# Second router's logits from the normalised rows and the memory's loads instead of from the normalised sums

### What is the reference?

```
x = x + 0.5 * ffn(layernorm(x))
x = x + attn(layernorm(x))
x = x + 0.5 * ffn(layernorm(x))

attn(x): gate  = sigmoid(x @ Wg + bg);  que = sigmoid(x @ Wq + bq)
         store = (x @ Wv) * gate * scale            # scale = sqrt(1 - 0.95)
         mem   = smear(store, 0.95)                 # y[t] = 0.95 * y[t-1] + store[t], along a sequence
         load  = mem * que * scale
         return load @ Wo
ffn(x):  logits  = x @ router_w.T                   # 32 experts
         probs   = softmax(logits);  e = argmax(probs);  p = max(probs)
         w_q     = clip(round(weight / 0.5), -1, 1)
         return p * (x @ (w_q * scale[:, None] * expert_masks[e]).T)
```

### Which lines change?

The logits of the second layer are linear in the sums x + attn. With m the router less its column mean, and since the layer norm's scale does not change which logit is largest, the kernel now forms, for each row, (normalised attention input · m) × standard deviation + load · (Wo m), which is the logits of the row before its scaling by the second layer norm. `memory_router` computes Wo m once in layer 1 (from a transposed Wo that is loaded in addition), `split_router` splits m into two f32r parts. On TensorE each group gets six f32r products of its transposed rows (`logits_of_x`), two FP32 products of its loads (`logits_of_memory`), one copy on ScalarE and four transposes to rows (`memory_logits_by_token`). The transposes of the normalised sums and the old logits are gone. On VectorE two operations per group join the two parts; softmax's exponentials and weights are taken once for all groups instead of once per group. The order of the queues changes with it, and constants' semaphores are merged.

```diff
+            def split_router():
+                dve.tensor_scalar(r_hi[:, :, E:2 * E], rT[:, :, :], 0.0, None, ALU.mult)
+                dve.tensor_scalar(r_lo[:, :, E:2 * E], rT[:, :, :], 0.0, None, ALU.mult)
+                dve.tensor_copy(r_hi[:, :, 0:E], r_mid[:, :, :]).then_inc(r_split, 1)
...
+                dve.memset(r_mem[:, :, 0:E], 0.0)
+                dve.wait_ge(r_mem_full, 1)
+                dve.tensor_scalar(r_mem[:, :, E:2 * E], R_MEM, GATE, None, ALU.mult).then_inc(r_mem_done, 1)
...
             def choose(L, g):
                 n = L * GROUPS + g
-                lg = LG[L][g].rearrange("p (j e) -> p j e", j=J)
                 dve.wait_ge(lg_ready, n + 1)
-                dve.tensor_reduce(top[:, tiles(g)], lg, AX.X, ALU.max).then_inc(top_done, 1)
+                if L == 0:
+                    lg = LG[g].rearrange("p (j e) -> p j e", j=J)
+                else:
+                    lg = lgx
+                    dve.wait_ge(std_done, g + 1)
+                    dve.tensor_tensor(lg[:, :, :], LG2[:, :, 0, :], std_mem[:, g, :].unsqueeze(2).to_broadcast([P, J, E]),
+                                      ALU.mult).then_inc(lgx_done, 1)
+                    dve.wait_ge(lgx_done, 2 * g + 1)
+                    dve.tensor_tensor(lg[:, :, :], lg[:, :, :], LG2[:, :, 1, :], ALU.add).then_inc(lgx_done, 1)
+                    dve.wait_ge(lgx_done, 2 * g + 2)
+                dve.tensor_reduce(top[:, tiles(g)], lg[:, :, :], AX.X, ALU.max).then_inc(top_done, 1)
...
# GpSimd's queue, second layer
-            for i in range(GROUPS + 3):
+            for i in range(GROUPS + 2):
                 if i + 2 < GROUPS:
                     inv_std("A", i + 2, QA + i + 2)
-                if i == 3:
-                    scatter(1, 0)
+                if 0 <= i - 2 < GROUPS:
+                    scatter(1, i - 2)
                 if 0 <= i - 1 < GROUPS:
                     inv_std("F", GROUPS + i - 1, GROUPS + i - 1)
-                if i > 3:
-                    scatter(1, i - 3)
...
# VectorE's queue, second layer
-            for i in range(GROUPS + 3):
+            for i in range(GROUPS + 2):
                 if i + 2 < GROUPS:
                     add_and_norm_mem(i + 2)
                 if i < GROUPS:
                     memory(i, 0)
+                if 0 <= i - 2 < GROUPS:
+                    number(1, i - 2)
                 if i + 1 < GROUPS:
                     low_mem(i + 1)
-                if i == 3:
-                    number(1, 0)
-                    top_weights_group(0)
                 if i + 2 < GROUPS:
                     norm_bias("A", i + 2, 2 * GROUPS + i + 2)
+                    std_of_mem(i + 2)
                 if i < GROUPS:
                     memory(i, 1)
                 if 0 <= i - 1 < GROUPS:
                     add_mem_and_norm(i - 1)
-                if i > 3:
-                    number(1, i - 3)
-                    top_weights_group(i - 3)
-                if 0 <= i - 1 < GROUPS:
+                    choose(1, i - 1)
                     norm_bias("F", GROUPS + i - 1, GROUPS + i - 1)
-                if 0 <= i - 2 < GROUPS:
-                    choose(1, i - 2)
+            scale_logits(1)
             too_many(1)
             set_flag(1)
+            top_weights(1)
...
# TensorE
+            def memory_router():
+                pe.wait_ge(wo_in, 16)
+                pe.wait_ge(lt_out, GROUPS)
+                for c in range(KC):
+                    for k in range(KC):
+                        ins = pe.matmul(R_MEM[:, c, :], wo_T_in[:, k, c * P:(c + 1) * P], r_mid[:, k, :],
+                                        start=(k == 0), stop=(k == KC - 1))
+                ins.then_inc(r_mem_full, 1)
+
+            def logits_of_x(g):
+
+                pe.wait_ge(r_split, 2)
+                if g > 0:
+                    pe.wait_ge(x2_done, 2 * g)
+                for a, (rx, xx) in enumerate(((r_hi, xa_hi), (r_lo, xa_hi), (r_hi, xa_lo))):
+                    for k in range(KC):
+                        pe.matmul(LT2, rx[:, k, :], xx[:, g % 2, k, :], start=(k == 0 and a == 0), stop=False)
+
+            def logits_of_memory(g):
+                pe.wait_ge(r_mem_done, 1)
+                pe.wait_ge(ld_done, KC * (g + 1))
+                for c in range(KC):
+                    ins = pe.matmul(LT2, r_mem[:, c, :], load[:, g % 2, c, :], start=False, stop=(c == KC - 1))
+                ins.then_inc(lt_full, 1)
+
+            def memory_logits_by_token(g):
+                pe.wait_ge(lt_out, GROUPS + g + 1)
+                pe.wait_ge(pos_done, GROUPS + g)
+                pe.wait_ge(low_f_done, 1)
                 for j in range(J):
-                    pe.wait_ge(xt_out, XT_FFN[1][g] + j // 2 + 1)
-                    for k in range(KC):
-                        ins = pe.matmul(LG[1][g][:, j * E:(j + 1) * E], xfT[:, k, j * P:(j + 1) * P], rT[:, k, :],
-                                        start=(k == 0), stop=(k == KC - 1))
+                    ins = pe.transpose(RT[:, 2 * j * E:2 * (j + 1) * E], ltT[:, g % 2, j * P:(j + 1) * P],
+                                       ident[0:2 * E, 0:2 * E])
                 ins.then_inc(lg_ready, 1)
...
             transpose_mem(0)
-            for i in range(GROUPS + 2):
+            for i in range(GROUPS + 1):
                 if i < GROUPS:
                     project(i, 0)
+                if i >= 1:
+                    logits_of_x(i - 1)
+                if i >= 2:
+                    ranks_before(1, i - 2)
+                    ranks(1, i - 2)
                 if i + 1 < GROUPS:
                     transpose_mem(i + 1)
-                if i == 3:
-                    ranks_before(1, 0)
-                    ranks(1, 0)
                 if i < GROUPS:
                     project(i, 1)
-                if 0 <= i - 1 < GROUPS:
+                if i >= 1:
+                    logits_of_memory(i - 1)
                     out_project(i - 1)
-                if i >= GROUPS:
-                    ranks_before(1, i - 3)
-                    ranks(1, i - 3)
-                if i >= 2:
-                    transpose_ffn(1, i - 2)
-                    logits(i - 2)
+                    memory_logits_by_token(i - 1)
             ranks_before(1, GROUPS - 1)
             ranks(1, GROUPS - 1)
```

More of the change, by code:

```diff
@@ L26, with macaron_block @@
 ATT_TURN = 12
-def macaron_block(nc, x, att_w, bias, weight_T, scale, masks_T, router_T, out):
+def macaron_block(nc, x, att_w, wo_T, bias, weight_T, scale, masks_T, router_T, out):
     B, S, D = x.shape
@@ L86, in macaron_block @@
         xt = sb("xt", [P, TILES, D])
-        xfT = sb("xfT", [P, KC, GT])
+        ltT = sb("ltT", [2 * E, 2, GT])
+        wo_T_in = sb("wo_T_in", [P, KC, D])
+        r_hi = sb("r_hi", [P, KC, 2 * E], F32R)
+        r_lo = sb("r_lo", [P, KC, 2 * E], F32R)
+        r_mem = sb("r_mem", [P, KC, 2 * E])
+        std_mem = sb("std_mem", [P, GROUPS, J])
+        lgx = sb("lgx", [P, J, E])
         xa_hi = sb("xa_hi", [P, 2, KC, GT], F32R)
@@ L156, in macaron_block @@
         LT = [PJ[1], PJ[0]]
[L159 to L164, removed]
+        LG = [O[g % 2][:, 0:J * E] for g in range(GROUPS)]
+        LG2 = RT[:, 0:2 * J * E].rearrange("p (j h e) -> p j h e", j=J, h=2)
+        RK = [PJ[2][:, 0:J * E], RT[:, 2 * J * E:3 * J * E]]
+        CN = RT[:, 3 * J * E:3 * J * E + E]
+        LOW = RT[:, 3 * J * E + E:3 * J * E + E + 1]
+        R_MEM = PJ[1][:, 0:KC * E].rearrange("p (k e) -> p k e", k=KC)
+        LT2 = O[1][0:2 * E, :]
         x_in = sems(*[f"x_in{g}" for g in range(GROUPS)])
@@ L169, in macaron_block @@
         lt_full, lt_out = sems("lt_full", "lt_out")
+        wo_in, r_split, r_mem_full, r_mem_done, std_done, lgx_done = sems("wo_in", "r_split", "r_mem_full", "r_mem_done", "std_done",
+                                                                          "lgx_done")
         w_in, r_in, b_in, scale_in, att_in = sems("w_in", "r_in", "b_in", "scale_in", "att_in")
         mask_in = sems(*[f"mask_in{c}" for c in range(CHUNKS)])
-        fill_done, filled = sems("fill_done", "filled")
-        iota_done, ident_done, ones_f_done, below_done = sems("iota_done", "ident_done", "ones_f_done", "below_done")
-        ones_done, consts_done, neg_half_done = sems("ones_done", "consts_done", "neg_half_done")
+        filled = sem("filled")
+        pool_const, dve_const = sems("pool_const", "dve_const")
+        ONES_F, NEG_HALF, IDENT, IOTA, BELOW = 1, 2, 3, 4, 5
+        ZEROS, ONES, DECAYS, EXPERT, PREFER = 1, 2, 3, 4, 5
         bias_ready, low_done, quant_done = sems("bias_ready", "low_done", "quant_done")
@@ L197, in macaron_block @@
                                                   "T", "xT", "w", "y", "yout", "back", "taken")} for L in range(2)]
-        F, A = [("F", False)] * 2, [("A", True)] * 2
+        A = [("A", True)] * 2
         uses = GROUPS * [("X", False)] * 2 + [("E", True)] * PAIRS + A
         XT_EXP = [2 * GROUPS, 0]
```

(126 more changed lines are left out.)

### What does the profiler show before the change?

The page is one execution under the profiler, slowest core; times in us unless marked ns, Lnnn a source line. Parts: engine busy times, 40 slices in busy tenths (PEclk is TensorE's granted clock), DMA queues, the critical chain, the costliest instruction groups (busy, mean ns, idle before and its releaser), DMA issues.

```text
span 248.7 us, 2941 instructions
## 1 busy us (share of the span) xinstructions
PE 153.0 (61%) x910; PEld 123.5 (50%) x910; DVE 160.7 (65%) x419; ACT 89.0 (36%) x150; POOL 77.8 (31%) x85
## 2 busy tenths in 40 slices
PE   4967630039999100899999999978405999900000
PEld 3532120039898100588888888866304999800000
DVE  6685387977889617599987877783502588813332
ACT  2562399934336001366456234245001243200000
POOL 1413767100000068780101015337540000017771
PEclk9997775555999855579999999996555699985555
DMA  6999999498995523320000001103229498534674
GB/s 196 336 428 357 423 423 426 182 304 299 270 306 173 171 65 86 89 81 20 0 4 0 0 0 45 42 1 109 74 83 342 137 294 280 177 114 136 194 216 131
DMA packets 26753, 43.62 MB, mean 175 GB/s; under 512 B 2288, under 2 KB 22896, under 8 KB 25072
## 3 DMA queue, kind: packets, MB, share of 16 engines
q1 hardware_dynamic: 23664, 35.04, 39.8%
q0 software_dynamic: 3072, 8.39, 10.9%
HBM read 24.55 MB, written 18.87 MB: 175 GB/s over the span
## 4 chain that ended last, share of the span: by engine, by line
PE 53%; issue 14%; DMA 10%; DVE 9%; POOL 8%; ACT 4%; POOLq 1%; SPq 0%; DVEq 0%; ACTq 0%
PE O L980 14%; PE XT L967 6%; POOL ring L336 6%; PE O L1040 6%; PE PV L1027 5%; PE PQ L1027 5%; PE PG L1027 4%; DMA ring<-results_by_expert,row 2%; PE PV L894 2%; PE XT L886 2%; DMA rows_by_expert<-xf,row 2%; PE PG L894 2%; DMA results_by_expert<-xf 2%; POOL rows_by_expert L332 2%; PE XT L862 2%
## 5 line engine op out<-in xcount | busy, mean ns | idle before, releaser
L336 POOL DMA_INDIRECT ring<-results_by_expert,row x32 | 32.4, 1014 | 92.1 <-issue 92.1
L967 PE MATMUL XT<-ident,ring 128*128 128x128 f32 x128 | 22.6, 310 | 29.4 <-DMA ring<-rows_by_expert 18.4
L980 PE MATMUL O<-w_exp,xs_hi 128*128 128x256 f32 x128 | 37.9, 326 | 2.3 <-DVE xs_lo L677 2.0
L332 POOL DMA_INDIRECT rows_by_expert<-xf,row x32 | 31.8, 995 | 23.3 <-DVE row L604 8.7
L462 ACT CAST xs_hi<-XT 128x512 fp32r<-128x512 f32 x32 | 18.8, 587 | 48.0 <-PE XT L967 48.0
L677 DVE TENSOR_TENSOR xs_lo<-XT,xs_hi 128x512 fp32r<-128x512 f32 x32 | 22.1, 690 | 19.0 <-ACT xs_hi L462 18.2
L980 PE MATMUL O<-w_exp,xs_lo 128*128 128x256 f32 x128 | 34.3, 299 | 0.0
L711 DVE SCALAR_TENSOR_TENSOR xt<-ring,half_w,xt 128x256 f32<-128x256 f32 x32 | 15.3, 483 | 29.3 <-DMA ring<-results_by_expert,row 29.3
L967 PEld LDWEIGHTS XT<-ident,ring 128*128 128x128 f32 x128 | 17.4, 161 | 29.5 <-DMA ring<-rows_by_expert 18.5
L980 PEld LDWEIGHTS O<-w_exp,xs_hi 128*128 128x128 f32 x128 | 26.8, 210 | 6.3 <-DVE xs_lo L677 5.8
L329 POOL TENSOR_TENSOR rstd<-var_eps,neg_half 128x4 f32<-128x4 f32 x12 | 12.4, 1029 | 47.6 <-DVE var_eps L566 47.6
(11 more groups left out here) (119 smaller groups left out, 270.5 us busy)
## 6 DMA issues: line engine op xcount, KB each, us to landing
w_mask<-in_masks_T SPq DMA_DIRECT2D x8, 1024.0 KB, 27.4
ring<-rows_by_expert SPq DMA_DIRECT2D x16, 512.0 KB, 4.9
results_by_expert<-xf SPq DMA_DIRECT2D x14, 512.0 KB, 3.2
rows_by_expert<-w_mask SPq DMA_DIRECT2D x4, 1024.0 KB, 13.5
xt<-in_x SPq DMA_DIRECT2D x4, 512.0 KB, 5.7
out_x<-xt SPq DMA_DIRECT2D x8, 256.0 KB, 2.7
work<-in_att_w SPq DMA_DIRECT2D x1, 1024.0 KB, 9.9
results_by_expert<-xf SPq DMA_DIRECT2D x4, 256.0 KB, 2.2
```

Of the source, the lines that this page charges most:

```text
L332: pool.indirect_dma_start(xs_dram, bass.IndirectOffsetOnAxis(ap=row[:, t:t + 1], axis=0), xf[:, t, :], None, bounds_check=LAST_ROW, oob_is ...
L336: pool.indirect_dma_start(yt[:, t, :], None, ys_dram, bass.IndirectOffsetOnAxis(ap=row[:, t:t + 1], axis=0), bounds_check=LAST_ROW, oob_is ...
L967: ins = pe.transpose(XT[b][:, at:at + P], xs[:, 2 * m + s, k * P:(k + 1) * P], ident[:, :])
L980: ins = pe.matmul(O[b][:, s * D:(s + 1) * D], part[:, b, (s * KC + k) * P:(s * KC + k + 1) * P], w_exp[:, 2 * q + s, k, :], start=(k == 0 ...
```

### What were the times without the change?

| what | value |
|---|---|
| time, median of 3 (range) | 249.79 us (249.71 to 256.68) |
| profiled execution, its time / its span | 250.47 us / 248.7 us |
| TensorE busy / VectorE busy | 153.0 us (61%) / 160.7 us (65%) |
| granted TensorE clock, mean of the span | 0.773 |
| granted clock, 115 to 170 us / 170 to 185 us | 1.00 / 0.50 to 0.52 |
| third group's output projection ends; fourth group's begins | 155.83 us; 159.03 us |
| last group's row numbers ready; its scatter's first DMA | 177.87 us; 178.67 us |
| first transpose of the second expert stage | 188.88 us |

### What was predicted before the run?

TensorE was taken to set the pace where the change acts. Last group's rows at about 181 us instead of 177.87 gave +3 us, a clock loss probably 2 us more: 255 us, range 250.5 to 259.

### What happened to the run time?

Change in run time: +2.3%.

The changed kernel takes 255.47 us (median of four, 253.64 to 256.95) against 249.75 us before: 1.0234 times as long, 95% interval 1.0191 to 1.0278. It is slower, by about 5.7 us.

A forecast was written before the change was run, and what follows sets the result against it.

The forecast's parts named there:

- No gain in work: TensorE, per group: about 3.2 us of transposes, copy wait and logits removed, 3.4 us of new products and transposes added.
- The order puts more groups of it ahead of the third group's sums: TensorE's queue: three groups' new logits, not two, precede the third group's sums, put at 163.0 instead of 155.83 us.
- TensorE as the pace up to the last rank, at full clock: From the third group's projections to the last rank, TensorE is the chain almost without a break, at granted clock 1.00.
- From the sums to the choice of expert 5.1 us, twice: Third and last groups: addition to variance 2.6 us, logits to choice 1.85, new VectorE steps about 0.6; 5.1 us each.
- TensorE held until about 168 by the third group's ranks: Third group's ranks, queued on TensorE ahead of the last output projection, wait until about 168 us.
- The last rows at 181 us, 3 us later: Last group's normalising, queued after its choice, ends about 181 us, where its row numbers came at 177.87: +3 us.
- The clock, probably 2 us: TensorE, idle about 3 us by the last memory logits and projection, probably loses clock, adding 2 us.
- The other side: Third group's choice comes before TensorE reaches its ranks; projection runs on at full clock, last scatter near 177, kernel 248 us.

### Why was the prediction right, and where it missed?

The prediction was 255 us, slower; the kernel takes 255.47 us, 5.7 us more than before. The main cause is TensorE's time for the new logits ahead of the third group's sums (the addition of the attention's result), most of all the two FP32 products of the loads: they take 1.86 us in each of the four groups, and with them left out the kernel took 247.09 us, 8.4 us less and 0.6% less than before the change. A pause of TensorE ahead of the last output projection is the second cost: with the order of three queues changed so that TensorE does not pause there, and all the work kept, the kernel took 252.23 us. No run took the f32r products of the rows away, or put the new logits back to one group ahead; their share is read from the chain of waits.

- **No gain in work.** The prediction put about 3.4 us of new TensorE work per group against 3.2 us taken away. Right in kind, a little low: the new work measured 3.64 us (1.39 + 1.86 + 0.39). The mis-sized terms are the FP32 pair, put at 1.7 us from the output projection's FP32 rows, and the four transposes, for which 0.3 us was left. Each FP32 product of 512 columns takes 0.93 us, four times the 0.233 us of a product of as many columns in f32r, the float32 type of the projections (1.40 us for six). The Trainium skill ("FP8 and Floating Point Precision", TensorE Precision Notes) has true FP32 as four passes through the array; the trace's ratio, 0.93 / 0.233 = 4.0, agrees if an f32r product is counted as one.
- **The order puts more groups of it ahead of the third group's sums.** The time was right: the sums were put at 163.0 us and came at 163.5, where they came at 155.8 before. The count beside it, three groups instead of two, was wrong: before the change one group's logits stood ahead of these sums, and about 163.0 comes out only with one (155.83 + 3 × 3.4 - 3.2 = 162.8).
- **TensorE as the pace up to the last rank, at full clock.** Wrong for the end of the kernel before: from 162.60 to 168.20 us its chain of waits went over VectorE and ScalarE, and from 170 us on the granted clock was 0.50 to 0.52. The sum did not use this, as it took that part from VectorE's rows.
- **From the sums to the choice of expert 5.1 us, twice.** Right: 5.0 us each time (163.5 to 168.5, 174.4 to 179.4).
- **TensorE held until about 168 by the third group's ranks.** Right in the trace: it went on at 168.55. That TensorE's queue alone holds the chain there was taken for granted. It does not: with these rank products moved between the two halves of the last output projection, and nothing else changed, the kernel took 254.94 us, as ScalarE's copy of the last logits stood behind a normalisation that waits for the same choice, and GpSimd's inverse deviation behind four scatters. Only with ScalarE's and GpSimd's queues reordered too did the price of the pause show: from the third group's sums to the last scatter 16.8 us instead of 19.0, and 252.23 us for the kernel against 255.47 and 256.90 us in two series of the changed kernel.
- **The last rows at 181 us, 3 us later.** The sum as it was added up gives 180.6; the rows were normalised at 181.7 us, 3.8 us after the time at which the last row numbers came before. It was short by 0.5 us at the third group's sums and by 0.7 us between the choice and the end of the last output projection: the ranks themselves (0.33 us) were not in it, the FP32 pair took 1.86 us instead of 1.7, and the projection 3.67 us instead of 3.45. From the last row to GpSimd's first transfer it took 0.87 us, from the row numbers 0.80 us before, so that part was in both, and the scatter began 3.9 us later.
- **The clock, probably 2 us.** This step missed in the first trace: after the pause the granted clock stayed at 1.00 from 168.7 to 172.5 us and the loss did not come. A second trace of the same kernel showed it, 0.56 in the same stretch and the products at 3.30 instead of 1.86 us; its scatter began 1.8 us later, and it took 256.35 us where the first took 253.64. Of the 2.7 us between the two traces 1.8 us stand at the scatter, the rest behind it. So the loss is there in some executions and not in others. That the forecast met the median within 0.5 us is partly luck: the part without the clock was forecast at 3 us and measured 3.8, and the clock's 2 us came in one trace of two.
- **The other side.** The condition named for 248 us, that the choice came before TensorE reached the ranks, did not occur. Its price looks too low: in the run with the three queues reordered TensorE went straight on at full clock, and still the last scatter started at 181.73 us, 16.8 us after the third group's sums, and the kernel took 252.23 us.

What is not settled is how often the clock falls in that pause: two traces show one of each, and the other executions have only their times and their mean granted clock.

### What carries over to other kernels?

Work taken off one engine's queue and put back as other work of the same length is no gain, and it is a loss where it lands ahead of the point that the last chain starts from: count the work ahead of that point, not the engine's total. Price a matmul from a row of the same type, as FP32 here cost four times f32r: the FP32 pair, priced so, was put at 1.7 us and took 1.86. When a wait at the head of a queue is moved, look for the other queues that stand behind the same event, since the wait turns up there; here moving TensorE's wait alone left 254.94 us, and with ScalarE's and GpSimd's orders changed as well it was 252.23 us.

### What did the runs show that was not expected?

The same kernel, with the same pause of about 2.6 us ahead of the last output projection, filled only by 0.65 us of short rank products, kept TensorE at a granted clock of 1.00 in one execution and got 0.56 over the next 3.8 us in another. The 1.44 us that this cost at the FP32 products behind the pause was most of the 1.76 us by which the last scatter was later. Why the two executions differ is not shown.

With the FP32 products left out, the third output projection took 3.47 us, and 3.67 us right behind them, for the same sixteen instructions at the same granted clock of 1.00. The cause stays open.
